# Pipelining two layers of a graph network by one graph: half projections between products, one graph's normalisation behind the next one's statistics

**Profile.** The page is one execution under the profiler, slowest core; times in us unless marked ns, Lnnn a source line. Parts: engine busy times, 40 slices in busy tenths (PEclk is TensorE's granted clock), DMA queues, the critical chain, the costliest instruction groups (busy, mean ns, idle before and its releaser), DMA issues. The chain is left out here.

```text
span 4740.4 us, 88929 instructions
## 1 busy us (share of the span) xinstructions
PE 3822.4 (81%) x27514; PEld 2553.0 (54%) x27514; DVE 3089.1 (65%) x12822; ACT 1244.2 (26%) x4316; POOL 1301.0 (27%) x5439
## 2 busy tenths in 40 slices
PE   6549999999999999999999998999600026778887
PEld 2238888877777766666665444454300024445554
DVE  3455555555555555657777996999999962336555
ACT  1212222222222233333332221222100000126666
POOL 0015555556666666664333000000000000000000
PEclk8869999999999999999999999999855558989988
DMA  1000000000000000000000000000000000000000
GB/s 38 22 26 2 2 2 2 2 2 2 2 2 2 2 2 2 2 2 1 1 1 1 0 0 0 0 0 0 0 0 0 0 8 4 0 2 10 7 7 14
DMA packets 29914, 20.24 MB, mean 4 GB/s; under 512 B 2672, under 2 KB 28784, under 8 KB 29552
## 3 DMA queue, kind: packets, MB, share of 16 engines
q1 hardware_dynamic: 29552, 15.80, 1.1%
HBM read 11.61 MB, written 4.19 MB: 3 GB/s over the span
## 5 line engine op out<-in xcount | busy, mean ns | idle before, releaser
L317 PE MATMUL bank<-below,ones 128*128 128x320 f32 (+2 forms) x1274 | 517.7, 488 | 0.0
L203 PEld LDWEIGHTS bank<-QX,v_col 128*128 128x128 f32 x2550 | 323.0, 189 | 302.7 <-DVE QX L521 292.4
L928 PE MATMUL bank<-junk,fm 128*128 128x512 f32 x1024 | 460.3, 592 | 0.0
L203 PE MATMUL bank<-PW 128*128 128x128 f32 (+13 forms) x2978 | 437.1, 281 | 1.2 <-DVE PW L551 0.4
L203 PE MATMUL bank<-QX,v_col 128*128 128x128 f32 x2550 | 411.8, 291 | 14.2 <-DVE QX L521 3.5
L203 PEld LDWEIGHTS bank<-PW 128*128 128x128 f32 x2978 | 381.7, 190 | 48.9 <-DVE PW L551 44.3
L203 PE MATMUL bank<-sc,ones 128*128 128x128 f32 x1532 | 330.9, 298 | 37.4 <-ACT arena L276 26.5
L2026 PE MATMUL bank<-stats,ones 128*128 128x1 f32 x2 | 0.6, 348 | 444.7 <-DVE stats L1334 444.7
L347 PE MATMUL bank<-X,arena 128*2 128x128 f32 x7392 | 320.3, 273 | 14.0 <-DVE PW L447 5.5
L928 PEld LDWEIGHTS bank<-junk,fm 128*128 128x128 f32 x1024 | 194.6, 190 | 244.9 <-issue 244.9
L495 DVE RECIPROCAL sc<-bank 128x1 f32<-128x1 f32 x372 | 62.7, 169 | 370.3 <-PE bank L203 370.3
(11 more groups left out here) (486 smaller groups left out, 8636.2 us busy)
## 6 DMA issues: line engine op xcount, KB each, us to landing
xs<-in_x SPq DMA_DIRECT2D x32, 256.0 KB, 3.0
out_dram<-arena SPq DMA_DIRECT2D x16, 256.0 KB, 2.3
adj<-in_adj SPq DMA_DIRECT2D x1, 1024.0 KB, 5.8
junk<-in_level_masks SPq DMA_DIRECT2D x1, 896.0 KB, 4.3
arena<-in_L_gnn_alpha_train SPq DMA_DIRECT2D x1, 256.0 KB, 2.7
arena<-in_L_gnn_b SPq DMA_DIRECT2D x4, 64.0 KB, 5.3
arena<-in_L_gnn_W SPq DMA_DIRECT2D x1, 192.0 KB, 2.4
w1raw<-in_L_gnn_W SPq DMA_DIRECT2D x1, 128.0 KB, 4.9
```

The costliest lines, as they stand in the source:

```text
L203: return e.matmul(o, weights, m, **kw)
L317: e.matmul(bank[7][:, 0:width], ones[:, :], below[:, 0, 0:width], start=True, stop=True)
L928: mm = e.matmul(bank[4 + k][:, :], hN[:, k, t, :], BT[:, t, :], start=False, stop=(t == T - 1))
```

**Starting point.**

| what | before |
| --- | --- |
| time, median of 3 runs (lowest to highest) | 4743.92 us (4742.43 to 4747.68) |
| the profiled execution, its own time | 4743.13 us |
| its span in the trace | 4740.4 us |
| PE busy | 3822.4 us (81%) |
| DVE busy | 3089.1 us (65%) |
| ACT busy | 1244.2 us (26%) |
| POOL busy | 1301.0 us (27%) |
| granted PE clock from 60 to 140 us (layer 0, first pass) | 1.00 |
| granted PE clock from 220 to 300 us (layer 0, last pass) | 0.50 |
| granted PE clock from 4000 to 4040, 4060 to 4100, 4140 to 4180 us (layer 2) | 0.94, 1.00, 0.94 |

**Computes.**

```python
def _L0_gnn_ref(features, A, W1, b1, g1, be1, W2, b2, g2, be2):
    ...
    A_hat = A_norm * dinv[:, None] * dinv[None, :]
    agg = jnp.einsum('nm,bmd->bnd', A_hat, features)
    x = agg.reshape(-1, d)
    h = jax.nn.relu(_batchnorm(x @ W1.T + b1, g1, be1))
    out = h @ W2.T + b2
    out = _batchnorm(out, g2, be2)
    return out.reshape(b, n, -1)

def _L2_gnn_ref(features, A, W1, b1, W2, b2):
    ...
    _, U = jnp.linalg.eigh(L_norm)
    agg = jnp.einsum('mn,bnd->bmd', U.T, features)
    h = jax.nn.relu(agg @ W1 + b1)
    out = h @ W2 + b2
    return jnp.einsum('nm,bmd->bnd', U, out)

x = _layernorm(x + _L0_gnn_ref(x, adj, ...), axis=-1)
x = _layernorm(x + _L1_gnn_ref(x, adj, ...), axis=-1)
x = _layernorm(x + _L2_gnn_ref(x, adj, ...), axis=-1)
x = _layernorm(x + _L3_gnn_ref(x, L3_gnn_W, adj), axis=-1)
```

**Modification.** Three loops are staggered. In the first pass of layer 0, TensorE aggregates graph b + 1 before it multiplies graph b with W1, and ScalarE's copies follow that order. In the last pass, ScalarE does the scaling instead of VectorE, and VectorE adds and takes the statistics of graph b (`arrive`) before it normalises graph b - 1 (`depart`). In layer 2, TensorE's projection of graph b + 1 is cut in two halves, one after graph b's product with W1 and one after its product with W2; VectorE finishes graph b - 1 before it adds the bias of graph b. Waits on a pair of graphs become waits on one graph: counters start at `AHEAD` = 2. The residual addition of layer 2 reads `XN`, not its copy. The order of additions is the same. In the diff, blank lines and long runs of removed lines, which stand in the listing above, are cut.

```diff
@@ -633,7 +633,9 @@
         b_h, b_o, b_z2, b_st = (sem("l0b_" + n) for n in "h o z2 st".split())
         c_y, c_t, c_r, c_v, c_ve, c_sq = (sem("l0c_" + n) for n in "y t r v ve sq".split())
-        def norm_vector(e, st, ve_sem, sq_sem, b, u, src, dst):
+        AHEAD = 2
+        def moments_of(e, st, ve_sem, u, src):
             for t in range(T):
                 ins_ = e.bn_stats(lbs[:, u, t, :], src[:, t, :])
@@ -643,6 +645,9 @@
                 ins_ = e.bn_aggr(lmv[:, u, t, :], lbs[:, u, t, :])
             st(ins_)
             e.tensor_scalar(lve[:, u, 0, :], lmv[:, u, :, 1], EPS, None, ALU.add).then_inc(ve_sem, 1)
+        def leave_norm(e, st, sq_sem, b, u, src, dst):
             e.wait_ge(sq_sem, b + 1)
             st(e.reciprocal(lve[:, u, 2, :], lve[:, u, 1, :]))
             for t in range(T):
@@ -650,6 +655,11 @@
                                        ALU.subtract, ALU.mult)
             st(ins_)
+        def norm_vector(e, st, ve_sem, sq_sem, b, u, src, dst):
+            moments_of(e, st, ve_sem, u, src)
+            leave_norm(e, st, sq_sem, b, u, src, dst)
         def norm_scalar(e, ve_sem, sq_sem, b, u):
             e.wait_ge(ve_sem, b + 1)
             e.activation(lve[:, u, 1, :], lve[:, u, 0, :], ACT.Sqrt).then_inc(sq_sem, 1)
@@ -661,18 +671,18 @@
             with e.Fori(0, B // 2) as bb:
                 for u in range(2):
                     b = bb * 2 + u
-                    e.wait_ge(a_agg, bb * 2 + MORE)
+                    e.wait_ge(a_agg, b + AHEAD - 1)
                     e.dma_start(xs[:, u, :, :], x_d[b]).then_inc(a_x2[u], 16)
-            e.wait_ge(a_agg, B + MORE)
+            e.wait_ge(a_agg, B + AHEAD)
             with e.Fori(0, B // 2) as bb:
                 for u in range(2):
                     b = bb * 2 + u
-                    e.wait_ge(c_r, bb * 2 + MORE)
+                    e.wait_ge(c_r, b + AHEAD - 1)
                     e.dma_start(xs[:, u, :, :], x_d[b]).then_inc(c_x2[u], 16)
         def l0_vector(e):
-            for first in (c_r, a_z1v, b_z2,):
-                e.sem_inc(first, MORE)
+            for first, ahead in ((c_r, AHEAD), (a_z1v, MORE), (b_z2, MORE)):
+                e.sem_inc(first, ahead)
             st = Steps(e, s_l0p)
             st(e.tensor_scalar(degs[:, 0, :], deg[:, 3, :], 1.0, None, ALU.add))
@@ -725,36 +735,59 @@
             st(e.tensor_tensor(SC2, bnt[:, 2, 0:1], GA2, ALU.mult))
             st(e.tensor_tensor(bnt[:, 3, 0:1], mv[:, 2, 0:1], SC2, ALU.mult))
             st(e.tensor_tensor(SH2, BE2, bnt[:, 3, 0:1], ALU.subtract))
-            with e.Fori(0, B // 2) as bb:
+            def arrive(b, u, bb, base):
+                e.wait_ge(c_t, b + 1 + AHEAD)
+                e.wait_ge(c_x2[u], 16 * (bb + 1))
+                e.tensor_tensor(res[:, u, :, :], bank[2 + u][:, :], xs[:, u, :, :], ALU.add).then_inc(c_r, 1)
+                e.wait_ge(c_r, b + 1 + AHEAD)
+                moments_of(e, Steps(e, c_v, base), c_ve, u, res[:, u, :, :])
+            def depart(b, u, base):
+                leave_norm(e, Steps(e, c_v, base), c_sq, b, u, res[:, u, :, :], XN[:, b, :, :])
+            arrive(0, 0, 0, 0)
+            arrive(1, 1, 0, 2)
+            depart(0, 0, 4)
+            with e.Fori(1, B // 2) as bb:
                 for u in range(2):
                     b = bb * 2 + u
...
+                    arrive(b, u, bb, b * 4 - 2)
+                    depart(b - 1, 1 - u, b * 4)
+            depart(B - 1, 1, B * 4 - 2)
         def l0_scalar(e):
-            for first in (a_aggc, a_z1a,):
-                e.sem_inc(first, MORE)
+            for first, ahead in ((a_aggc, AHEAD), (a_z1a, MORE)):
+                e.sem_inc(first, ahead)
             e.wait_ge(s_l0p, 1)
             e.activation(degs[:, 1, :], degs[:, 0, :], ACT.Sqrt).then_inc(s_prepa, 1)
             for k in range(2):
                 e.wait_ge(s_l0w, k + 1)
                 e.activation((w1T[:, :], w2T[:, :, :])[k], bank[k][:, 0:HID], ACT.Copy).then_inc(s_l0wc, 1)
-            with e.Fori(0, B // 2) as bb:
+            def gather(b, u):
+                e.wait_ge(a_agg, b + 1 + AHEAD)
+                e.activation(fm[:, u, :], bank[u][:, :], ACT.Copy).then_inc(a_aggc, 1)
+            def hidden(b, u):
+                e.wait_ge(a_z, 2 * b + 1)
+                e.activation(z1[0][:, bass.ts(b, N)], bank[4 + 2 * u][:, :], ACT.Identity,
+                             bias=B1[:, 0:1]).then_inc(a_z1a, 1)
+            gather(0, 0)
+            gather(1, 1)
+            hidden(0, 0)
+            e.wait_ge(a_z, 2)
+            gather(2, 0)
+            hidden(1, 1)
+            with e.Fori(1, B // 2 - 1) as bb:
                 for u in range(2):
                     b = bb * 2 + u
-                    e.wait_ge(a_agg, b + 1 + MORE)
-                    e.activation(fm[:, u, :], bank[u][:, :], ACT.Copy).then_inc(a_aggc, 1)
-                    e.wait_ge(a_z, 2 * b + 1)
-                    e.activation(z1[0][:, bass.ts(b, N)], bank[4 + 2 * u][:, :], ACT.Identity,
-                                 bias=B1[:, 0:1]).then_inc(a_z1a, 1)
+                    e.wait_ge(a_z, 2 * b)
+                    gather(b + 1, 1 - u)
+                    hidden(b, u)
+            e.wait_ge(a_z, 2 * (B - 2))
+            gather(B - 1, 1)
+            hidden(B - 2, 0)
+            hidden(B - 1, 1)
             e.wait_ge(a_bn, 2)
             e.activation(bnt[:, 1, :], bnt[:, 0, :], ACT.Sqrt).then_inc(a_bnr, 1)
             e.wait_ge(a_bn, 6)
@@ -768,13 +801,41 @@
                     ins_.then_inc(b_h, 1)
             e.wait_ge(a_bn, 8)
             e.activation(bnt[:, 1, 0:1], bnt[:, 0, 0:1], ACT.Sqrt).then_inc(a_bnr, 1)
-            with e.Fori(0, B // 2) as bb:
+            def scaled(b, u):
+                e.wait_ge(c_t, b + AHEAD - 1)
+                e.activation(fm[:, u, :], z2[:, bass.ts(b, N)], ACT.Identity, scale=SC2, bias=SH2).then_inc(c_y, 1)
+            e.wait_ge(a_bn, 12)
+            scaled(0, 0)
+            scaled(1, 1)
+            norm_scalar(e, c_ve, c_sq, 0, 0)
+            with e.Fori(1, B // 2) as bb:
                 for u in range(2):
-                    norm_scalar(e, c_ve, c_sq, bb * 2 + u, u)
+                    b = bb * 2 + u
+                    scaled(b, u)
+                    norm_scalar(e, c_ve, c_sq, b - 1, 1 - u)
+            norm_scalar(e, c_ve, c_sq, B - 1, 1)
         def l0_tensor(e):
-            for first in (a_agg, c_t, b_o,):
-                e.sem_inc(first, MORE)
+            for first, ahead in ((a_agg, AHEAD), (c_t, AHEAD), (b_o, MORE)):
+                e.sem_inc(first, ahead)
+            def gather(b, u, bb):
+                e.wait_ge(a_x2[u], 16 * (bb + 1))
+                e.wait_ge(a_aggc, b + AHEAD - 1)
+                for t in range(T):
+                    mm = e.matmul(bank[u][:, :], xs[:, u, t, :], AhT[:, t, :], start=(t == 0), stop=(t == T - 1))
+                mm.then_inc(a_agg, 1)
+            def hidden(b, u, bb):
+                e.wait_ge(a_aggc, b + 1 + AHEAD)
+                e.wait_ge(a_z1a, bb * 2 + MORE)
+                e.wait_ge(a_z1v, bb * 2 + MORE)
+                for c in range(HC):
+                    e.matmul(bank[4 + 2 * u + c][:, :], w1T[:, c * P:(c + 1) * P], fm[:, u, :],
+                             start=True, stop=True).then_inc(a_z, 1)
             e.wait_ge(s_l0p, 6)
             for t in range(T):
                 mm = e.matmul(bank[2][:, t * P:(t + 1) * P], degs[:, 3, t:t + 1].to_broadcast([P, P]), ident[:, :],
@@ -789,20 +850,16 @@
             mm.then_inc(s_l0w, 1)
             e.wait_ge(s_l0wc, 2)
             e.wait_ge(s_l0p, 9)
...
+            gather(0, 0, 0)
+            with e.Fori(0, B // 2 - 1) as bb:
+                b = bb * 2
+                gather(b + 1, 1, bb)
+                hidden(b, 0, bb)
+                gather(b + 2, 0, bb + 1)
+                hidden(b + 1, 1, bb)
+            gather(B - 1, 1, B // 2 - 1)
+            hidden(B - 2, 0, B // 2 - 1)
+            hidden(B - 1, 1, B // 2 - 1)
             with e.Fori(0, B // 2) as bb:
                 for u in range(2):
                     b = bb * 2 + u
@@ -1523,64 +1580,93 @@
             with e.Fori(0, B // 2) as bb:
                 for u in range(2):
                     b = bb * 2 + u
-                    e.wait_ge(e_r, bb * 2 + MORE)
+                    e.wait_ge(e_a, b + AHEAD - 1)
                     e.tensor_copy(xs2[u], XN[:, b, :, :]).then_inc(e_x, 1)
         def l2_tensor(e):
+            def project(b, u, ts):
+                if 0 in ts:
+                    e.wait_ge(e_x, b + 1)
+                    e.wait_ge(e_ac, b + AHEAD - 1)
+                for t in ts:
+                    mm = e.matmul(bank[u][:, :], xs2[u][:, t, :], U[:, t, :], start=(t == 0), stop=(t == T - 1))
+                if T - 1 in ts:
+                    mm.then_inc(e_a, 1)
+            def body(b, u, last=False):
+                e.wait_ge(e_ac, b + 1 + AHEAD)
```

(67 more changed lines are left out.)

**Outcome.** Run time went down by 2.5%.

The changed kernel takes 4631.15 us (median of 4 runs, 4625.67 to 4635.83) against 4745.80 us before in the same comparison: a ratio of 0.9754, 95% interval 0.9740 to 0.9768. Its profiled execution took 4634.82 us.

What follows compares the result with a forecast made beforehand. The prediction took VectorE to pace layer 0's normalisation and TensorE to bound the spectral layer. Savings of 32 + 10 + 45 = 87 us, all on the path, gave 4744 - 87 = 4657 us, with 4640 to 4685 in 8 of 10 cases.

Steps and rivals of the forecast that it cites:

- TensorE's waits in the spectral layer: Spectral layer: waits of 13.2, 12.4, 11.0 and 10.9 us would be covered by half projections and closing products; 45 of 47.5 us go.
- 10 of the 11.0 us that TensorE waited for ScalarE's copy: Aggregation of layer 0: another graph's product would cover TensorE's 11.0 us of waits for ScalarE's copy; 10 us go.
- VectorE pace the last pass of layer 0: Normalisation of layer 0: VectorE, with only its own work, takes 4.05 us a graph; 98.5 us become 64 plus 2; 32 go.
- VectorE's work fit between two closing products: Spectral layer: VectorE's addition and norm (4.05 us) and bias addition (0.7) fit into 6.1 us, so TensorE stays the bound.
- the closing products would cover GpSimd's copy: Spectral layer, before the projection: the closing products would cover TensorE's 10.9 us of waits for GpSimd's copy.
- no gain from the clock: Both dense stretches: no further gain counted, as the granted clock was already 0.94 to 1.00 there.
- a lower clock in the tridiagonalisation: 2,900 us tridiagonalisation: denser products or the shorter half-clock stretch ahead lower its clock; 5% costs 145 us, giving 4802; slower: 0.02.

**Why the direction was right and the size too small.**

The main cause of the 114.7 us is that TensorE, which paces the first pass of layer 0 and the spectral layer, no longer stops for other engines. In the spectral layer it stopped 55 times before and 3 times after: the layer went from 210.0 to 149.5 us, and with that layer's code put back alone the kernel took 4690.85 instead of 4630.24 us. The first pass of layer 0 gave 20.7 us more in the same way, and its last pass 33.5 us by a shorter chain on VectorE. Forecast were 45, 10 and 32 us.

- The forecast took TensorE's waits in the spectral layer, 47.5 us, and counted 45 us of them. The mechanism was right and the term was mis-sized: the layer lost 60.5 us. The step that failed was to take the idle time that the profile's groups by line give for the whole cost of a stop. Of the 47.5 us of idle time 3.7 are still there, so 43.8 went; the other 16.6 us went out of TensorE's busy time, 162.4 us before and 145.8 after. Two closing products fewer that ran in part at half the clock make 2 x 1.63 = 3.3 of these, and the remaining 13.3 us over 52 stops fewer are 0.26 us a stop: the last instruction before a stop runs out uncovered (0.17 us, counted as busy), and the first ones behind it take 0.05 to 0.10 us longer. Putting stops back one kind at a time measured 0.22 us (one stop per graph in the spectral layer), 0.25 (three) and 0.26 (one in layer 0) beyond their idle time. The Trainium skill, in TensorE: Matmul & The Clock Gate, section Single matmul latency, has a warm bf16 matmul alone at (398 + N)/2.4 ns, of which 166 ns don't depend on N. The 0.17 us here are near that, but not an independent check: these products are fp32, one instruction with N = 512 is shown at 0.59 us where that formula gives an estimate of 0.38, and the ends of matmuls in this profile are modelled. The Trainium skill's Perfetto Trace Analysis, section Identifying the Most-Contended Engine, warns that the busy share of matmuls is not a good measure of how close a kernel is to its limit, because matmuls are pipelined. This case agrees: the same products in the spectral layer were busy for 162.4 us and then for 145.8, only 3.3 us of it by the clock.
- In the first pass of layer 0 the forecast counted 10 of the 11.0 us that TensorE waited for ScalarE's copy. The pass lost 20.7: the 11.0, plus 3.1 us of waits for loads, which the sum left out and which loads that start a graph earlier took away, plus 23 stops x 0.27 = 6.2, together 20.3. With TensorE's and ScalarE's old order alone put back, the pass took 107.4 instead of 91.5 us.
- The forecast had VectorE pace the last pass of layer 0 at 4.0 us a graph, so that 32 us go. That was right: 4.04 us and 33.5. With the norm put back directly behind its statistics the pass took 76.7 instead of 69.6 us, so moving the scaling to ScalarE, with waits on one graph, made 26.4 of it. The kernel's time rose by only 1 to 2 us with that edit (4632.18 us), so the stagger's 7 us are shown in the stage and not in the kernel.
- The forecast had VectorE's work fit between two closing products, with TensorE as the bound of the spectral layer. That was right: TensorE's period of 8.81 us has no wait. That the closing products would cover GpSimd's copy (10.9 us of waits) was not what took that wait away: it was gone as well with the projections put back in sequence, where the copy waits on one graph instead of a pair.
- The forecast took no gain from the clock. That was nearly right: one closing product ran in part at half the clock after the change and three before, 3.3 us. But the clock was closer than thought: with the projections put back in sequence and the looser waits kept ten did, nine more than in the changed kernel, and the nine cost 15 us.
- The way to a slower time that was named, a lower clock in the tridiagonalisation, didn't come: the stages from the setup of layer 1 to the eigenvectors took 3691.3 to 3695.2 us in eight traces, 3692.2 in that of the kernel before, with a granted clock of 0.92 in each.

In the profiled pair the three changed stretches lost 114.7 us and the other stages grew by 7.0, so the span fell by 107.7. That the medians differ by 114.7 us as well is chance; in a second comparison they differed by 107.1 (4737.31 against 4630.24 us).

**What to carry to other kernels.**

Price a stop of TensorE by the period with it and without it, or by its idle time plus the last instruction's uncovered part and the slower restart, not by the idle column alone: a wait of 0.69 us here cost 0.95 us of the period, over a third more. Where several stops fall in one period, half a product of the next item behind each can remove all of them (17 us for the split against the whole, 60 us for all). Looser waits with the projections left in sequence brought nothing here, as the clock took back what they gave.

**What the runs showed of the hardware.**

With three waits of 0.7 to 1.1 us in a period of 12 us, TensorE's granted clock fell in every period from the seventh graph on: the 32 instructions of the closing product took 5.4 instead of 3.84 us, stretches of 10 us showed as little as 0.83 instead of 1.00, and from 4032 to 4035 us, within one such product, it was 0.50 (1.2 GHz). In the first six graphs the same waits left it at 1.00, and with one stop of 0.8 us in 9.9 us, or none, it stayed at 1.00 until the last graph. More waiting alone does not explain it: the spectral layer as it was before has a further wait of 1.56 us in every second graph, and only three such products of 16. The pattern is no accident of a run: with that layer's old code the same three of 16 closing products were long in both traces, although the layer began 52 us earlier in one. What decides it is open.
